# Second layer norm from a residual kept in SBUF, in groups of four tiles, with the gate/up products of the first token half first

**Profiler page.** The page is one execution under the profiler, slowest core; times in us unless marked ns, Lnnn a source line. Parts: engine busy times, 40 slices in busy tenths (PEclk is TensorE's granted clock), DMA queues, the critical chain, the costliest instruction groups (busy, mean ns, idle before and its releaser), DMA issues.

```text
span 4353.1 us, 53985 instructions; the slowest of 8 cores (4332.6 to 4353.1 us)
## 1 busy us (share of the span) xinstructions
PE 4198.7 (96%) x19224; PEld 1872.8 (43%) x19224; DVE 2821.5 (65%) x3225; ACT 588.0 (14%) x1008; POOL 236.0 (5%) x337
## 2 busy tenths in 40 slices
PE   6999999985999999999999999999999999999998
PEld 1444444432444444444444444444444444444443
DVE  6142001358878778877778877778766666667675
ACT  0000102341111111111111111111101111111111
POOL 0000000010000000000000000000001111111000
PEclk8999999997999999999999999999999999999999
DMA  7844555385333333333333333333368797888865
GB/s 127 126 61 71 76 74 87 111 244 156 117 113 114 114 107 114 116 113 117 114 104 117 114 113 128 107 104 124 115 201 210 157 224 172 209 203 194 219 179 114
DMA packets 134661, 585.57 MB, mean 135 GB/s; under 512 B 15296, under 2 KB 21472, under 8 KB 100608
## 3 DMA queue, kind: packets, MB, share of 16 engines
q0 software_dynamic: 47760, 232.05, 26.7%
q1 hardware_dynamic: 86640, 350.07, 25.2%
HBM read 523.73 MB, written 125.44 MB: 149 GB/s over the span
## 4 chain that ended last, share of the span: by engine, by line
PE 89%; DMA 6%; DVE 3%; issue 1%; ACT 1%; SPq 0%; POOL 0%; DVEq 0%; ACTq 0%; POOLq 0%
PE bank L1169 69%; PE bank L998 8%; PE bank L1021 5%; PE bank L1175 2%; DMA xo<-xin 1%; DMA ring<-hb_scr 1%; PE bank L1059 1%; PE bank L1096 1%; DMA rr<-y 1%; DMA y<-row 1%; PE bank L1182 1%; DMA x<-xin 1%; PE bank L1139 1%; PE bank L984 1%; PE bank L981 0%
## 5 line engine op out<-in xcount | busy, mean ns | idle before, releaser
L1169 PE MATMUL bank<-t,wsl 128*128 128x512 bf16 x5504 | 1245.6, 379 | 7.5 <-DVE t L628 4.8
L1169 PE MATMUL bank<-ring,dsl 128*128 128x512 bf16 x4816 | 1057.1, 380 | 15.4 <-DMA ring<-hb_scr 12.5
L1169 PE MATMUL bank<-b,wsl 128*128 128x512 bf16 x4128 | 921.6, 380 | 0.0
L1169 PEld LDWEIGHTS bank<-t,wsl 128*128 128x128 bf16 x5504 | 538.7, 98 | 658.6 <-issue 10.9
L1169 PEld LDWEIGHTS bank<-ring,dsl 128*128 128x128 bf16 x4816 | 471.7, 98 | 590.4 <-issue 27.9
L1169 PEld LDWEIGHTS bank<-b,wsl 128*128 128x128 bf16 x4128 | 404.6, 98 | 489.1 <-issue 3.9
L429 DVE SCALAR_TENSOR_TENSOR wsl<-stg,sz 128x2048 bf16<-128x2048 uint16 x258 | 582.3, 2284 | 0.0
L659 DVE TENSOR_TENSOR row<-bank,row 128x512 f32<-128x512 f32 x150 | 103.8, 692 | 477.7 <-PE bank L1169 218.8
L998 PE MATMUL bank<-x,w_bf 128*128 128x512 bf16 x1536 | 359.2, 390 | 21.8 <-DVE x L384 16.6
L442 DVE SCALAR_TENSOR_TENSOR dsl<-dstg,dsc 128x1408 bf16<-128x1408 uint16 (+4 forms) x288 | 305.5, 1107 | 0.8 <-DMA dstg<-dq 0.8
L908 ACT ACTIVATE row<-bank 128x512 f32<-128x512 f32 x150 | 89.6, 597 | 1267.4 <-PE bank L1169 1254.7
(11 more groups left out here) (138 smaller groups left out, 2865.5 us busy)
## 6 DMA issues: line engine op xcount, KB each, us to landing
stg<-guq SPq DMA_DIRECT2D x172, 1024.0 KB, 5.3
dstg<-dq SPq DMA_DIRECT2D x96, 704.0 KB, 6.8
y<-row POOLq DMA_DIRECT2D x128, 512.0 KB, 6.9
w_bf<-wqkv POOLq DMA_DIRECT2D x40, 1024.0 KB, 10.9
hb_scr<-hao POOLq DMA_DIRECT2D x43, 896.0 KB, 4.7
ring<-hb_scr POOLq DMA_DIRECT2D x21, 1408.0 KB, 15.0
sz<-gusz SPq DMA_DIRECT2D x86, 256.0 KB, 2.7
dstg<-dq SPq DMA_DIRECT2D x32, 640.0 KB, 6.7
```

The source lines that it names most:

```text
L1169: last = e.matmul(out=bank[:], lhsT=wslot(m, u)[:, j * 128:(j + 1) * 128], rhs=b[:, j * 512:(j + 1) * 512], start=(start and j == 0), stop ...
```

**Starting point.**

| what | value |
|---|---|
| time, median of 3 | 4356.23 us (4353.16 to 4454.67) |
| profiled execution: its own time, span | 4354.63 us, 4353.1 us (cores 4332.6 to 4353.1) |
| busy share of the span: PE, DVE, ACT, POOL | 96%, 65%, 14%, 5% |
| out projection on PE, 512 matmuls (L1139) | 126.5 us busy |
| sums for the norm on PE, 64 + 64 (L1123, L1126) | 24.9 + 25.1 us busy |
| residual tiles on DVE, 64 (L567) | 47.5 us busy, 67.3 us idle before them |
| norm: multiply, subtract on DVE, 64 each (L537, L543) | 44.0 + 43.7 us busy; 22.0 us idle before the multiplies, 21.2 of it for the reload |
| reciprocal of the deviation on DVE (L552) | 3352 ns each |
| one weight decode, one weight sum on DVE (L429, L505) | 2282 ns, 1217 ns |
| PE waits for the norm (L1155) and for t2 (L1169) | 33.0 us, 4.8 us |
| PE busy, granted clock, 1000 to 1020 us | 9.42 of 20 us, 0.66 |
| PE busy, granted clock, 1020 to 1040 us | 10.16 of 20 us, 0.75 |
| PE busy, granted clock, 1040 to 1060 us | 7.87 of 20 us, 0.50 |
| PE busy, granted clock, 1060 to 1080 us | 12.96 of 20 us, 0.72 |

**Task.**

```python
x = L0_attn_x                                   # [4, 2048, 4096] f32
x = x + attn(layernorm(x), Wqkv, bqkv, Wo, bo)  # one head of 1024, out: [.., 1024] @ Wo + bo
# second half of the layer: int4 weights, groups of 128 inputs
w = (q.reshape(out, g, 128) - zeros[:, :, None]) * scales[:, :, None]
xn   = layernorm(x)                             # the second layer norm, no scale or bias
gate = xn @ Wg.T ; up = xn @ Wu.T               # 4096 -> 11008
x = x + (silu(gate) * up) @ Wd.T                # 11008 -> 4096
```

**Modification.** The residual tiles stay in SBUF in sixteen buffers of four tiles (8 KB a partition each); they are stored to y in sixteen transfers of 1 MB, and the reloads are gone. The norm works in place on four tiles an instruction, with the row statistics broadcast, and one pair of statistics buffers serves both halves. After the out projection TensorE does a0(0), the first half's group sums, b1(0), a0(1) and b1(1), and adds the two zero-point terms when xg1 is there, before the second half's group sums. VectorE makes two of step 1's weights and its zero weights before it normalises the second half; s2(0) and s4(0) move behind the first half's norm. The first gate/up weights are loaded once the attention's last transposes are done. The buffers of the later stages move to other places.

```diff
-        return {"a0": 1, "b1": 2, "c3": 3, "a2": 4, "a4": 5, "a5": 7, "c6": 8}[k]
+        return {"a0": 1, "b1": 2, "c3": 5, "a2": 6, "a4": 7, "a5": 8, "c6": 9}[k]
+    if m == 1:
+        return {"a0": 3, "b1": 4, "c3": 10, "a2": 11, "a4": 12, "a5": 14, "c6": 15}[k]
...
+        s_r1 = [[at(f"r1_0_{g}", k, 2048, F32) for g, k in enumerate((0, 8, 16, 24, 48, 56, 128, 136))],
+                [at(f"r1_1_{g}", 64 + 8 * g, 2048, F32) for g in range(8)]]
+        s_r1b = [at(f"r1b{i}", 198.5 + i, 512, BF16) for i in range(4)]
+        s_r1q = [at(f"r1q{i}", 202.5 + i, 512, BF16) for i in range(4)]
+        s_rs2 = at("l2_rs", 164, 512, F32)
+        s_mr2 = at("l2_mr", 166, 512, F32)
+        s_xf1 = at("xg_f1", 198.5, 512, F32)
...
+        def r1_tile(n):
+
+            j = n % NHC
+            return s_r1[n // NHC][j // 4][:, (j % 4) * 512:(j % 4 + 1) * 512]
...
-            def load_rr(m):
-                t, j = m // NHC, m % NHC
-                e.wait_ge(st_r1[m % 4], 16 * (m // 4 + 1))
-                if m >= 4:
-                    e.wait_ge(v_n2, m - 3)
-                e.dma_start(out=s_rr[m % 4][:],
-                            in_=d_y[j, :, t * 512:(t + 1) * 512]).then_inc(ld_rr[m % 4], 16)
-
-
             e.wait_ge(t_pv, 16)
             for n in range(4):
                 load_xo(n)
+            e.wait_ge(t_ot, 8)
             load_weights(0)
             for n in range(4, 2 * NHC):
                 load_xo(n)
                 if n == 24:
                     load_weights(1)
-                if n >= 36:
-                    load_rr(n - 36)
-            for m in range(28, 2 * NHC):
-                load_rr(m)
             for m in range(2, NM):
                 load_weights(m)
 
...
 
...
-            def norm_mul(m):
-                e.wait_ge(ld_rr[m % 4], 16 * (m // 4 + 1))
-                rr = s_rr[m % 4][:]
-                e.tensor_mul(out=rr, in0=rr, in1=s_rs2[m // NHC][:]).then_inc(v_m2, 1)
-
-            def norm_sub(m):
-                t, j = m // NHC, m % NHC
-                e.wait_ge(v_m2, m + 1)
-                xn = ((s_b11, s_b21), (s_b12, s_b22))[t][j // 16]
-                e.tensor_sub(out=xn[:, (j % 16) * 512:(j % 16 + 1) * 512], in0=s_rr[m % 4][:],
-                             in1=s_mr2[t][:]).then_inc(v_n2, 1)
-
-            def ln2_stats(t):
-                s1, s2 = bk[4 + t], bk[6 + t]
+            def norm_mul(g):
+
+                t = g // 8
+                if t == 1 and g == 8:
+                    e.wait_ge(v_n2, 8)
+                e.wait_ge(a_rb, 8 * (g + 1))
+                e.wait_ge(st_r1[g % 8], 16 * (t + 1))
+                r4 = s_r1[t][g % 8][:].rearrange("p (c w) -> p c w", c=4)
+                e.tensor_mul(out=r4, in0=r4, in1=s_rs2[:].unsqueeze(1).to_broadcast([128, 4, 512])).then_inc(v_m2, 1)
+
+            def norm_sub(g):
+                t = g // 8
+                e.wait_ge(v_m2, g + 1)
+                if g >= 1:
+                    e.wait_ge(v_n2, g)
+                xn = ((s_b11, s_b21), (s_b12, s_b22))[t][g % 8 // 4]
+                e.tensor_sub(out=xn[:, g % 4 * 2048:(g % 4 + 1) * 2048].rearrange("p (c w) -> p c w", c=4),
+                             in0=s_r1[t][g % 8][:].rearrange("p (c w) -> p c w", c=4),
+                             in1=s_mr2[:].unsqueeze(1).to_broadcast([128, 4, 512])).then_inc(v_n2, 1)
+
+            def ln2_variance(t):
                 e.wait_ge(a_l2, 2 * t + 1)
-                e.scalar_tensor_tensor(out=s_t2[t][:], in0=s2[:], scalar=1.0 / H, in1=s_t2[t][:],
+                e.scalar_tensor_tensor(out=s_rs2[:], in0=bk[6 + t][:], scalar=1.0 / H, in1=s_rs2[:],
                                        op0=ALU.mult, op1=ALU.subtract).then_inc(v_l2, 1)
+
+            def ln2_scale(t):
                 e.wait_ge(a_l2, 2 * t + 2)
-                e.reciprocal(out=s_rs2[t][:], in_=s_t2[t][:]).then_inc(v_l2, 1)
+                e.reciprocal(out=s_rs2[:], in_=s_rs2[:]).then_inc(v_l2, 1)
                 e.wait_ge(v_l2, 3 * t + 2)
-                e.scalar_tensor_tensor(out=s_mr2[t][:], in0=s1[:], scalar=1.0 / H, in1=s_rs2[t][:],
+                e.scalar_tensor_tensor(out=s_mr2[:], in0=bk[4 + t][:], scalar=1.0 / H, in1=s_rs2[:],
                                        op0=ALU.mult, op1=ALU.mult).then_inc(v_l2, 1)
                 e.wait_ge(v_l2, 3 * t + 3)
 
...
                 j = n % NHC
                 e.wait_ge(t_d, n + 1)
                 e.wait_ge(ld_xo[n % 4], 16 * (n // 4 + 1))
-                if n >= 4:
-                    e.wait_ge(st_r1[n % 4], 16 * (n // 4))
-                    e.wait_ge(a_rb, 2 * (n - 4) + 2)
-                e.scalar_tensor_tensor(out=s_r1c[n % 4][:], in0=bk[n % 4][:], scalar=s_bo[:, j:j + 1],
+                e.scalar_tensor_tensor(out=r1_tile(n), in0=bk[n % 4][:], scalar=s_bo[:, j:j + 1],
                                        in1=s_xo[n % 4][:], op0=ALU.add, op1=ALU.add).then_inc(v_r1, 1)
...
                 if n == 18:
-                    make_s2(0)
-                if n == 20:
-                    make_s4(0)
-                if n == 22:
                     make_b(0)
                 if n == 35:
-                    ln2_stats(0)
-                if n >= 36:
-                    norm_mul(n - 36)
-                    if n >= 37:
-                        norm_sub(n - 37)
-            for m in range(28, NHC):
-                norm_mul(m)
-                norm_sub(m - 1)
-            norm_sub(NHC - 1)
-
-            ln2_stats(1)
-            e.wait_ge(v_n2, NHC)
-            for m in range(NHC, 2 * NHC):
-                norm_mul(m)
-                if m > NHC:
-                    norm_sub(m - 1)
-                if m == NHC + 12:
+                    ln2_variance(0)
+                    ln2_scale(0)
+                if n >= 36 and n % 4 == 0:
+                    norm_mul((n - 36) // 4)
+                if n >= 36 and n % 4 == 2:
+                    norm_sub((n - 36) // 4)
+            norm_mul(7)
+            norm_sub(7)
+
+            e.wait_ge(v_n2, 8)
+            make_s2(0)
+            ln2_variance(1)
+            make_s4(0)
+            ln2_scale(1)
+            make_a11(1)
+            make_a12(1)
+            make_b(1)
+            for g in range(8, 16):
+                norm_mul(g)
+                norm_sub(g)
+                if g == 9:
                     e.wait_ge(a_xg, 2)
+                    e.wait_ge(v_r1, 2 * NHC)
                     e.scalar_tensor_tensor(out=s_xg1[:], in0=s_xh1[:], scalar=s_msk[:, 1:2], in1=bk[6][:],
                                            op0=ALU.mult, op1=ALU.add).then_inc(v_xg, 1)
-            norm_sub(2 * NHC - 1)
-
-            for i in range(4):
-                e.wait_ge(st_r1[i], 16 * 16)
-            e.wait_ge(a_rb, 4 * NHC)
-            e.wait_ge(v_n2, 2 * NHC)
+
+            e.wait_ge(v_n2, 16)
...
                 if m + 1 < NST:
-                    make_a11(m + 1)
-                    make_a12(m + 1)
+                    if m > 0:
+                        make_a11(m + 1)
+                        make_a12(m + 1)
                     make_a21(m + 1)
                     make_a22(m + 1)
...
             def group_sums(t, b1, b2, bank):
                 for j in range(NHC):
-                    if t == 1:
-                        e.wait_ge(v_n2, NHC + j + 1)
+                    if j % 4 == 0:
+                        e.wait_ge(v_n2, 8 * t + j // 4 + 1)
                     x = (b1, b2)[j // 16]
...
+                if m < 2:
+                    return
                 if m < NM:
                     e.wait_ge(v_b, 3 * m + 3)
-                    if m == 0:
-                        e.wait_ge(v_xg, 1)
                     last = zeros(bk[3 * (m % 2) + 1], m, 0, s_xg1)
...
-            e.wait_ge(v_n2, NHC)
+            e.wait_ge(v_n2, 4)
+            e.wait_ge(v_r1, 2 * NHC)
+            a0(0)
             e.wait_ge(v_l2, 3)
             e.wait_ge(ld_grp, 32)
             group_sums(0, s_b11, s_b21, bk[6])
-            e.wait_ge(v_r1, 2 * NHC)
-            a0(0)
+            b1(0)
+            a0(1)
+            b1(1)
+            e.wait_ge(v_xg, 1)
+            e.wait_ge(v_b, 6)
+            zeros(bk[1], 0, 0, s_xg1).then_inc(t_p, 1)
+            zeros(bk[4], 1, 0, s_xg1).then_inc(t_p, 1)
             e.wait_ge(v_l2, 6)
             group_sums(1, s_b12, s_b22, bk[7])
-            b1(0)
             e.wait_ge(v_t2, 2)
             c3(0)
             e.wait_ge(v_t2, 6)
             a2(0)
             a4(0)
-            a0(1)
             a5(0)
             e.wait_ge(v_t2, 8)
             c6(0)
             for m in range(1, NST):
                 c3(m)
                 a2(m)
-                b1(m)
+                if m > 1:
+                    b1(m)
...
-            for n in range(2 * NHC):
-                t, j = n // NHC, n % NHC
-                e.wait_ge(v_r1, n + 1)
-                e.dma_start(out=d_y[j, :, t * 512:(t + 1) * 512], in_=s_r1c[n % 4][:]).then_inc(st_r1[n % 4], 16)
+            for g in range(16):
```

(100 more changed lines are left out.)

**Effect.** Run time went down by 0.66%.

The changed kernel takes 0.9934 of the time before (95% interval 0.992 to 0.9948), 29 us of 4356, so about 4327 us by that ratio; its own median over all 20 runs is 4324.43 us. (The median of before over all 20 runs, 4406.84 us, holds disturbed runs, which the ratio leaves out.) The profiled execution took 4323.31 us against 4354.63 before.

What follows compares the result with a forecast made beforehand. TensorE, nearly always busy after the changed stage, was taken to bound the kernel, so savings reach the end. Out projection 20, norm tail 9 and after the norm 7 us sum to 36: 4356 - 36 = 4320 us, range 4304 to 4338.

Steps and rivals of the forecast that it cites:

- Where the change acts, and that it reaches the end: Between out projection and steady gate/up stage, about 820 to 1104 us; a microsecond saved there should reach the end.
- Out projection: Out projection: the four-buffer limit and 16.8 MB of reloads go, so waits for transfers shrink; 20 us taken.
- The 7.5 us: Out projection: the one wait where small stores hold the residual buffers should vanish, 7.5 us.
- The second term: Out projection: the late load of x that fell beside reloads should vanish, 14 us.
- Tail of the norm: Last residual tile to the end of the second normalisation: 64 us falls to 55 us, 9 us less.
- After the norm: After the second normalisation: two second-step products already done, 3.6 us each, VectorE not taking it back; 7 us.
- The way to the other side: Out projection: bursts of 1 MB stores starve 256 KB loads of x, 3 us per store; 4368 us, no own chance.

**Why the prediction was wrong in its largest term, with a time inside its range.**

The main cause of the gain is that the reloads of the residual are gone from the second part of the out projection, where about half of their 16.8 MB were read beside the loads of x. From the first half's statistics to the last residual tile the cores took 75.4 us before and 63.3 after (mean of eight); with the reloads put back alone, 74.7. That is 12 of the 31 us by which the cores' mean span fell. In that part VectorE had waited 9.2 us for reloads and 6.5 us for x, and afterwards for neither. The second norm's shorter tail gives 8, the order of work on VectorE and TensorE after it 6 to 7, the first part of the out projection 2 to 3.

- **Where the change acts, and that it reaches the end: right.** From the first residual tile to the end of step 0's last product the cores gained 25.8 us, and b1(1), done ahead of the second norm, 3.6 more: 29.4 us, and the cores' mean span fell by 30.9.
- **Out projection, 20 us predicted, 14.6 measured: the step that failed.** It took 7.5 us for a store that held a buffer and 14 us for a load of x beside the reloads, from the chain of one core, and let both vanish. The 7.5 us were the term that did not come. The buffer wait did vanish, but loads of x were late at about the same place, 8.6 and 7.8 us, and the part up to the first half's statistics fell only from 93.3 to 90.8 us. VectorE's waits for stores there fell from 4.2 us to none, and those for x rose from 17.3 to 21.4 (means of eight). Transfers ran at 243 GB/s there before and 247 after: the limit went, the bytes stayed. With seven eighths of that part's stores left out, these two waits were gone and the part took 81.4 us. The second term came to 12.1 us for 14, but partly by luck: beside the 14 us wait for x that part of the chain held 8.7, 6.2 and 7.7 us of waits for reloads and 7.6 and 7.0 us for x, which the prediction did not count; after the change VectorE waited 8.4 us for TensorE in that part, 1.2 before (means of eight). The 2.5 us of the first part may even be the larger stores: with 256 KB stores from the resident residual it took 93.7 us. The prediction had also read the slowest core alone: the residual tiles of the slowest core after ended 20.5 us earlier than those of the slowest core before, where the mean of eight ended 14.5 us earlier.
- **Tail of the norm, 9 us predicted, 8.3 measured: right in size.** From the last residual tile to the norm's end it took 64.4 us and then 56.1; the prediction had 64 and 55. The 56.1 are, on the slowest core, 12.2 us to the end of the statistics, 5.7 for the decodes and zero weights and 38.2 for the eight groups, where it had 12, 6 and 36. With one tile an instruction the tail was 60.4 us, 0.6 us of it waits that only that kernel has, so four tiles an instruction bring 3.7 of the 8.3. An instruction of four tiles took 2.20 us from start to start, and 2.46 where the next one waited for it, where the prediction had 2.25 for either. Before, VectorE waited 10.0 us in this stretch for reloads (mean of eight), after it for none; the decodes, weight sums and zero weights moved into it take 8.0 us. So most of what the absent reloads gave here was spent on moved work. With reloads put back, but issued early and into resident buffers, it stayed at 56.1, so reloading as such does not cost there; whether the four small buffers or the late issue did was not isolated. The Trainium skill, page VectorE: DVE Perf Modes, section "The TRN2 errata", says that SBUF latency is exposed between instructions, so that one large tile pays it once. The traces agree in direction: 2.20 us from start to start for 2048 columns, and 0.60 us for each 512, so 0.2 us saved for four.
- **After the norm, 7 us predicted, about 6.5 measured, by another road.** The prediction gave it to two products done early and said VectorE would not take it back. VectorE did take one back: c6(0), the last product of step 0, waited up to 2.9 us for its addition, and ScalarE's copies were waited for where a0(1) had stood. With TensorE's old order the stretch from the norm's end to c6(0)'s end was 34.3 us with a0(1) and b1(0) in it, and 34.7 without them, so moving them was worth nothing and only b1(1)'s 3.6 us was real. The other 3 us go with VectorE's new order, two decodes made before the norm and small work moved behind t2 and t4 (37.6 us before, 34.3 with the change but TensorE's old order); how they divide was not isolated.
- **The way to the other side, large stores that starve the loads of x: not seen.** With 64 stores of 256 KB in place of 16 of 1 MB the second part of the out projection took 63.1 us against 63.3, and the first 93.7 against 90.8: the small stores were, if anything, the slower ones. The Trainium skill, page DMA: Bandwidth & Descriptors, section Bandwidth, advises transfers of 1 MiB or more; the trace agrees weakly at most, with 3 us in one run for 64 stores of 256 KB.

Summed, 36 us were predicted and the ratio gives 29 (23 to 35 by its interval). The excess is for the most part the 5.4 us of the out projection, the waits for x that came where the buffer wait had been.

**What to carry to other kernels.**

Here, with the DMA engines 0.86 busy, lifting a buffer limit moved the wait to the next transfer (4.2 us of waits for stores less, 4.1 us for x more), and taking bytes away shortened the stretch. So ask of a wait for a buffer whether the transfers behind it have room. A product moved ahead of a chain was worth its 3.6 us only where TensorE alone set the pace; the two that had filled waits for another engine gave nothing. Where waits for transfers differ from core to core, take a transfer term from the mean of all cores and not from the slowest one's chain.

**What the runs showed of the hardware that was not expected.**

- Moving a 2.25 MB weight load from the first part of the out projection (247 GB/s, DMA share 0.89) into the second (218 GB/s, 0.73) took 11.0 us from the first and gave 7.8 to the second, though the second had a share of 0.73 only.
- 16.8 MB of reloads put back into resident buffers cost 11 us, all of it before the last residual tile; the norm's tail, through which the rest of them ran, stayed at 56.1 us.
- In one execution of the changed kernel the part from the first residual tile to the first half's statistics took between 84.2 and 95.3 us on the eight cores, while the norm's tail took 56.1 us on each.
